# Group numbers kept as int16, four a turn with one of them unused

**Profile.** The page is one execution under the profiler, slowest core; times in us unless marked ns, Lnnn a source line. Parts: engine busy times, 40 slices in busy tenths (PEclk is TensorE's granted clock), DMA queues, the critical chain, the costliest instruction groups (busy, mean ns, idle before and its releaser), DMA issues.

```text
span 794.7 us, 15933 instructions
## 1 busy us (share of the span) xinstructions
PE 591.4 (74%) x4430; PEld 482.6 (61%) x4431; DVE 427.4 (54%) x1283; ACT 260.7 (33%) x657; POOL 373.5 (47%) x455
## 2 busy tenths in 40 slices
PE   0156699999977786977879778889997782667871
PEld 0145266667765676876778677667775551567760
DVE  6755867777753344543445434446776631355550
ACT  0013055555532233322334323454543130222220
POOL 6422687777704200057721200077744577066763
PEclk9975599999999888888999888999998766698895
DMA  7999515556404833368444433322210442443410
GB/s 239 321 278 336 148 41 131 132 130 164 119 4 75 295 90 98 93 168 287 139 124 118 117 89 89 107 73 80 80 33 0 183 168 106 130 129 110 112 52 0
DMA packets 126765, 103.07 MB, mean 130 GB/s; under 512 B 10213, under 2 KB 115842, under 8 KB 125936
## 3 DMA queue, kind: packets, MB, share of 16 engines
q10 hardware_dynamic: 58480, 37.39, 16.8%
q1 hardware_dynamic: 54608, 35.00, 15.6%
q0 software_dynamic: 13648, 30.32, 12.2%
HBM read 49.82 MB, written 48.58 MB: 124 GB/s over the span
## 4 chain that ended last, share of the span: by engine, by line
PE 52%; issue 14%; DVE 13%; DMA 7%; POOL 5%; ACT 3%; ACTq 2%; DVEq 1%; SPq 0%; POOLq 0%
PE psum L1328 10%; PE psum L1361 9%; DVE arena L309 4%; PE psum L1310 4%; PE psum L1343 4%; PE psum L1217 3%; POOL slots_f L514 3%; PE psum L1327 3%; DMA rows<-slots 3%; PE psum L1360 2%; PE psum L1411 2%; PE psum L1226 2%; DMA stage<-token_rows 2%; PE psum L1200 2%; ACTq L892 2%
## 5 line engine op out<-in xcount | busy, mean ns | idle before, releaser
L1328 PE MATMUL psum<-arena,leaf_place 128*128 x504 | 128.5, 342 | 0.0
L1361 PE MATMUL psum<-arena,leaf_place 128*128 x504 | 125.4, 336 | 0.0
L454 POOL DMA_INDIRECT slots<-token_rows,dest x96 | 106.0, 1104 | 36.9 <-issue 29.0
L458 POOL DMA_INDIRECT sort_then_gather<-sorted_out,dest x64 | 60.6, 947 | 100.1 <-DMA sorted_out<-leaf_place 72.9
L1327 PE MATMUL psum<-arena,hot 96*128 96x136 bf16 x252 | 61.4, 244 | 57.9 <-issue 56.6
L737 DVE TENSOR_SCALAR low<-psum 128x21 bf16<-128x21 f32 x84 | 15.8, 188 | 152.0 <-PE psum L1328 151.8
L1310 PE MATMUL psum<-eye,rows 128*128 128x128 f32 x252 | 74.8, 303 | 23.7 <-DMA rows<-slots_f 17.2
L1361 PEld LDWEIGHTS psum<-arena,leaf_place 128*128 128x128 f32 x504 | 88.2, 219 | 5.6
L1328 PEld LDWEIGHTS psum<-arena,leaf_place 128*128 128x128 f32 x504 | 87.8, 218 | 6.3
L521 POOL DMA_INDIRECT out<-leaf_place,arena x63 | 61.9, 983 | 46.3 <-DVE leaf_place L757 29.5
L309 DVE TENSOR_TENSOR arena<-arena 128x480 f32<-128x480 f32 (+14 forms) x210 | 72.3, 427 | 11.1 <-ACT arena L935 10.8
(11 more groups left out here) (198 smaller groups left out, 1243.6 us busy)
## 6 DMA issues: line engine op xcount, KB each, us to landing
rows<-slots SPq DMA_DIRECT2D x63, 192.0 KB
sorted_out<-leaf_place ACTq DMA_DIRECT2D x63, 192.0 KB, 2.1
slots_f<-unused_row ACTq DMA_DIRECT2D x6, 1349.2 KB
slots<-unused_row ACTq DMA_DIRECT2D x8, 1008.0 KB
arena<-in_w POOLq DMA_DIRECT2D x16, 272.0 KB, 5.7
arena<-in_w POOLq DMA_DIRECT2D x16, 256.0 KB, 5.8
arena<-slots_f SPq DMA_DIRECT2D x21, 193.5 KB
slots<-unused_row ACTq DMA_DIRECT2D x1, 4032.0 KB
```

The source lines that it names most:

```text
L454: pool.indirect_dma_start(slots[r], bass.IndirectOffsetOnAxis(ap=dest[:, t, r:r + 1], axis=0), xn_all[:, t, :], None).then_inc(scattered[r ...
L458: pool.indirect_dma_start(to, None, sorted_out[r], bass.IndirectOffsetOnAxis(ap=at[:, tile, r % QKV:r % QKV + 1], axis=0)).then_inc(done, 16)
L1328: last = T.matmul(to, rowsT[b][:, t * P:(t + 1) * P], w1_v[:, bass.ds(g * COLS, COLS)], start=False, stop=True)
L1361: last = T.matmul(to, hidT[b][:, t * P:(t + 1) * P], w2_v[:, bass.ds(g * D, D)], start=False, stop=True)
```

**Old kernel.**

- median of 3 runs: 798.42 us (790.46 to 803.53)
- the profiled execution: 796.33 us, span 794.7 us
- TensorE (PE) busy: 591.4 us, 74% of the span
- VectorE (DVE) busy: 427.4 us, 54%
- GpSimd (POOL) busy: 373.5 us, 47%
- ScalarE (ACT) busy: 260.7 us, 33%
- mean granted TensorE clock: 0.864
- chain that ended last: PE 52%, issue 14%, DVE 13%, DMA 7%
- DMA: 103.07 MB, mean 130 GB/s

**Reference program.**

```
def _fff(x, nw, nb, w1, b1, w2, b2, act):
    node = jnp.zeros(x.shape[:2], dtype=jnp.int32)
    for _ in range(DEPTH):
        logit = jnp.einsum('bsd,bsd->bs', x, nw[node]) + nb[node]
        node = 2 * node + 1 + (logit > 0).astype(jnp.int32)
    leaf = node - NN
    h = act(jnp.einsum('bsd,bsdl->bsl', x, w1[leaf]) + b1[leaf])
    return jnp.einsum('bsl,bsld->bsd', h, w2[leaf]) + b2[leaf]
...
q, k, v = (_fff(xn, ..., relu) for each of the three trees)
att = softmax(q @ k.T / sqrt(D))
y = xn + att @ v
out = y + _fff(y, f_nw, ..., gelu)
```

**Modification.** The row of group numbers becomes int16 in place of int32 and is laid out as tree, turn, four numbers, of which the fourth is never used; every tree has room for one turn more than it needs. VectorE clears it once at the start and then writes the numbers into it with strides. In a passage of the loop TensorE now reads 16 values (32 bytes) that start 16 bytes after those of the passage before; before, it read 12 values (48 bytes) that started 24 bytes after. In the unrolled turns it reads four values of 2 bytes instead of three of 4 bytes.

```diff
--- before.py
+++ after.py
@@ -17,6 +17,7 @@
 FP32 = mybir.dt.float32
 BF16 = mybir.dt.bfloat16
 I32 = mybir.dt.int32
+I16 = mybir.dt.int16
 ACT = mybir.ActivationFunctionType
 ALU = mybir.AluOpType
 AXIS = mybir.AxisListType
@@ -44,6 +45,7 @@
 PIECES_F, ZERO_PARTS_F = 6, 112
 TRIO = 3
 TRIOS = SLOT_TILES // TRIO
+GPT = TRIO + 1
 W_PIECES = 8
 PARTS = 3
 B2_LEN = LPG * GROUPS * D
@@ -128,7 +130,7 @@
     group_hot = [sb("group_hot", [PARTS * GROUPS, QKV * P], BF16), sb("group_hot_f", [PARTS * GROUPS, P], BF16)]
     group_id = sb("group_id", [PARTS * GROUPS, 1])
     hot = [sb(f"hot_{b}", [PARTS * GROUPS, TRIO], BF16) for b in range(2)]
-    group_row = [sb("group_row", [1, QKV * P], I32), sb("group_row_f", [1, P], I32)]
+    group_row = [sb("group_row", [1, QKV, TRIOS + 1, GPT], I16), sb("group_row_f", [1, 1, TRIOS + 1, GPT], I16)]
     picked = sb("picked", [P, TPB, QKV * GROUPS])
 
     moments = picked[:, :, :].rearrange("p t w -> p (t w)")[:, 0:TILES * 6].rearrange("p (t m) -> p t m", m=6)
@@ -608,6 +610,8 @@
             dve.wait_ge(s["consts"], CONSTS)
             dve.wait_ge(s["root_in"], 32)
             step(V.tensor_scalar_mul(threshold[:, :], threshold[:, :], -1.0))
+            for row in group_row:
+                V.memset(row[:, :, :, :], 0)
             for t in range(TRIO + 1):
                 last = V.tensor_scalar(from_tile[:, t:t + 1], row_id[0:TRIO * PARTS * LPG, :], float(t * PARTS * LPG), None,
                                        ALU.is_ge)
@@ -639,7 +643,9 @@
                 V.tensor_scalar_min(group_colc[:, 0:trees], group_col[:, 0:trees], float(GROUPS - 1)).then_inc(
                     s["gcol_ready" + f], 1)
                 dve.wait_ge(s["grow_ready" + f], 1)
-                V.tensor_copy(group_row[1 if f else 0][:, :], bank(5, trees * P)[0:1, :])
+                V.tensor_copy(group_row[1 if f else 0][:, :, 0:TRIOS, 0:TRIO],
+                              bank(5, trees * P)[0:1, :].rearrange("p (r j) -> p r j", r=trees)[:, :, 0:SLOT_TILES].rearrange(
+                                  "p r (n t) -> p r n t", t=TRIO))
                 V.tensor_scalar(group_hot[1 if f else 0][:, :], bank(5, trees * P)[0:PARTS * GROUPS, :], group_id[:, :], None,
                                 ALU.is_equal).then_inc(s["group_ready" + f], 1)
 
@@ -1294,12 +1300,12 @@
 
             def groups_of(r, it, k, trios=1):
 
-                row = group_row[r // QKV]
-                at = (r % QKV) * P + (it * 2 + k) * TRIO
+                row = group_row[r // QKV].rearrange("p r n t -> p (r n t)")
+                at = ((r % QKV) * (TRIOS + 1) + it * 2 + k) * GPT
                 values = nc.values_load_multi_w_load_instructions(
-                    row[0:1, bass.ds(at, trios * TRIO)], engines=[mybir.EngineType.PE], min_val=0, max_val=GROUPS - 1,
+                    row[0:1, bass.ds(at, trios * GPT)], engines=[mybir.EngineType.PE], min_val=0, max_val=GROUPS - 1,
                     skip_runtime_bounds_check_because="a count of groups, limited to the last one")[1]
-                return [values[n * TRIO:(n + 1) * TRIO] for n in range(trios)]
+                return [values[n * GPT:n * GPT + TRIO] for n in range(trios)]
 
             def leaf_rows_t(r, it, k, tiles=range(TRIO)):
                 b, turn = turn_of(r, it, k)
```

**Predicted.** TensorE was taken to bound the leaf stages, pausing to read group numbers. Shorter pauses (40 us) and a steadier clock (43 us), less some 8 us, took 75 from 798: 723 us, 703 to 765 in 8 of 10 cases.

**After the run.** Run time went up by 15.4%.

The changed kernel took 916.63 us (median of 4 runs, 913.95 to 919.23) against 800.79 us for the kernel before (median of 4 runs): a ratio of 1.154, with a 95% interval of 1.141 to 1.166. It is slower by some 116 us. The profiled execution took 918.95 us with a span of 917.3 us, 122.6 us more than the span before.

The account below looks back on a forecast made before the run.

Parts of the forecast that it names:

- Where it bounds: Head of each leaf-stage loop passage: TensorE sets the pace, standing 56.6 us before first products while it reads group numbers.
- The alternation of long and short pauses as an effect of the start address: Heads of passages: aligned runs come in wide pieces, about 0.54 us; starts 8 bytes past come value by value, 3.0 us.
- The clock, second term: TensorE's work after a long pause: without the pause the granted clock stays up, saving 16 times 2.7 us, 43 us.
- The rival: Group-number reads: 2-byte numbers come one by one even aligned, 4 us pauses in 36 passages, about 900 us; slower had 0.15.
- The sum: Whole kernel: 83 us gained on the path, some 8 us taken back, so 798 less 75, 723 us.
- The first term: Heads of loop passages: with every start aligned, 16 pauses shrink from 3.0 to about 0.5 us, saving 40 us.
- The 8 us taken back for GpSimd: Last tree: GpSimd's three scatters a turn cost 2.95 us, as much as TensorE's turn, and transfers come closer; some 8 us lost.
- The small costs: Two memsets, the unused fourth value and the single loads of the last turns: under 2 us together.

**Why the prediction was wrong.**

The prediction was 723 us, faster; the change took 916.63 us, slower.

**The main cause.** TensorE's instruction stream reads 2-byte values one after the other, even from an aligned start, at 0.23 us each. A passage of the loop reads 16 of them with one instruction of some 4.4 us, and TensorE stands for 3.7 us on average in every passage, where before only every second passage had a long pause, of 3.0 us for 12 values. The same table in int32, with the same layout and the same 16 values, took 749.03 us, with reads of 1.4 us and pauses of 0.9 us. That type alone is 168 us. The kernel before with nothing but its table in int16 took 863.48 us, and in the fourth to the ninth passage of its first tree the reads of twelve values took 3.4 to 3.5 us, from starts at a multiple of 16 bytes and off it alike.

**Where it bounds: right.** The prediction put the cost at the head of each passage of TensorE's loop over two turns, where TensorE waits for nothing but its own reads of the group numbers. There the idle time went from 56.6 to 136.1 us.

**The alternation of long and short pauses as an effect of the start address: right, for 4-byte values.** Int32 values pause 0.9 us for sixteen when every start is a multiple of 16 bytes, and 3.9 us when the same table is moved by 8 bytes (749.03 and 921.79 us for the kernels).

**The step that failed.** It is "16 pauses shrink from 3.0 to about 0.5 us, 40 us". It carried what the trace had shown of 4-byte values over to 2-byte values; no row of the kernel before had a 2-byte read in it. In place of sixteen long pauses and twenty short ones, 1.5 us on average, came thirty-six long ones, 3.7 us on average. In the four trees TensorE's idle time grew by 73.7 us.

**The clock, second term: right in its mechanism, with the sign turned.** The prediction took back 43 us because without long pauses the clock would stay up. With them in every passage it fell in every passage: in one, 4.1 us at a granted clock of 0.58, then 3.4 us at 1.00, then the pause. TensorE's work in the trees took 44.5 us more. With the table in int32 and pauses of 0.9 us the clock stood at 1.00 through a passage, and the same work took 5.8 us in place of 7.4 to 8.6. The Trainium skill, in "TensorE: Matmul & The Clock Gate", Part 1, states that the gate follows how busy TensorE has been and has two levels, 1.2 and 2.4 GHz; these windows agree.

**The rival: right in mechanism, near in size, and given too small a chance.** "2-byte numbers are read one by one even when aligned", pauses of 4 us in all 36 passages and about 900 us, with a chance of 0.15. Measured were 3.7 us on average and 916.63 us. The 900 us is lower than the prediction's own terms give: 36 pauses of 4 us are 88 us more than the 56 of before, and a lower clock in twenty more passages, at 2.7 us each, is 54 us, which makes 940. That it came near the measured time is in part luck. The diff held the warning: it changed two things, start and type, and the trace spoke for one.

**The sum would have been too large even with wide reads.** With the int32 table the kernel gained 49 us, not 75. The first term was put at 40 us, and TensorE's idle time before the first product of a turn fell by 27.6, from 56.6 to 29.0 us: the pause for 16 aligned values is 0.9 us and not the 0.5 us that 12 aligned values showed, so the twenty short pauses of before grew too. The clock's term was put at 43 us, and TensorE's busy time fell by 32.0, from 591.4 to 559.4 us. It took 2.7 us for each of the sixteen passages after a long pause, from one window, but the next of them cost only 1.7 us more than 5.75 us, at a granted clock of 0.78:

```profile
300.90:308.50 7.60, 7.42 (x50) 6.80 (x50) 3.32 (x14) 2.10 (x7) 0.00 (x0) 0.78 0.22 59
```

**The 8 us taken back for GpSimd: about right in total for the int32 table, with a term left out.** There the last tree's stretch took 72.9 us against 66.0 in the v tree, and the chain that ended last holds GpSimd's scatters to the output, with this on its page:

```profile
PE 45%; DVE 14%; issue 13%; DMA 11%; POOL 9%; ACT 4%; DVEq 1%; ACTq 1%; SPq 0%; POOLq 0%
PE psum L1334 7%; PE psum L1367 6%; POOL out L523 5%; DMA rows<-slots 4%; DVE arena L311 4%; PE psum L1223 4%; POOL slots_f L516 3%; PE psum L1316 3%; DMA stage<-token_rows 3%; PE psum L1349 3%; PE psum L1417 2%; PE psum L1232 2%; PE psum L1333 2%; PE psum L1206 2%; DVE path L602 2%
```

The prediction priced the three scatters of a turn by their busy time, 2.95 us. In a passage of the last tree they follow each other every 1.29 us, with 0.30 us between them, so that a turn costs 3.9 us and a passage 7.7, and VectorE waits for a scatter to land before it can write the next results:

```profile
681.00 0.98 POOL L523 DMA_INDIRECT out<-leaf_place,arena  x1 [0.30 <-issue]
...
681.87 0.56 DVE L763 TENSOR_TENSOR leaf_place<-psum,arena 128x384 f32<-128x384 f32 x1 [2.35 <-DMA out<-leaf_place,arena]
...
682.29 0.98 POOL L523 DMA_INDIRECT out<-leaf_place,arena  x1 [0.30 <-issue]
683.58 0.98 POOL L523 DMA_INDIRECT out<-leaf_place,arena  x1 [0.30 <-issue]
```

The last tree's passages average 7.6 us there, those of the v tree 6.7. So by these rows GpSimd sets the pace of the last tree with the int32 table; no kernel was run that takes the scatters away. In the changed kernel GpSimd waits more than before (75.2 us ahead of the scatters in place of 46.3), so nothing is bound by it there.

**The small costs: about right.** They were put under 2 us. VectorE's busy time moved by 0.5 us for the two memsets and the strided copy. The 24 reads for single turns took 0.98 us or more in place of 0.77 or more, and TensorE's idle time before the first products outside the heads of the loop went from 1.0 to 3.0 us.

**What to carry to other kernels.**

A read of values into registers can stand on the critical path although no engine is busy with it and the wait is put down to "issue": look for such a wait ahead of the first product of a loop's passage, for whether it changes with the address, and for the TENSOR_LOAD record of the line that reads, which has the length of the read. What a trace shows of such reads holds for the type and the start that were read: change one of the two at a time, and keep a table of numbers for registers in 4-byte values with every run at a multiple of 16 bytes and four values or a multiple of four long (749 us), rather than make it smaller (917 us) or leave every second start askew (798 us). A pause of 3 us or more on TensorE here cost 1.7 to 2.8 us again in the work after it, by the clock.

**What the runs showed of the hardware.**

- Fewer bytes cost more time: 32 aligned bytes as sixteen 2-byte values took a read of 4.4 us and paused TensorE 3.9 us, 64 aligned bytes as sixteen 4-byte values 1.4 us and 0.9 us.
- One by one, a value costs 0.23 us, from pauses of 2.95 us for 12 and 3.87 us for 16 and from reads of 3.46 and 4.37 us; the 4-byte values off a multiple of 16 bytes keep the same pace, a read of 4.41 us and a pause of 3.92 us for 16. The Trainium skill, in "Runtime: NRT & Kernel Launch", Instruction fetch mechanics, gives about 200 ns a register for TENSOR_LOAD, and says that this holds even in bulk; the page speaks of registers loaded from HBM, and the table here lies in SBUF. The reads one by one are near that figure. The aligned 4-byte ones are not: by it sixteen would take an estimated 3.2 us, and they took 1.10 to 1.54 us.
- Aligned 4-byte values come four at a time, as far as the lengths show: the shortest reads were 0.33 us for 4 values, 0.86 us for 12 and 1.10 us for 16, some 0.25 us for each four more. A read of three 4-byte values took 0.77 us at its shortest, at a multiple of 16 bytes and off it, so the fourth, unused value more than halves the time where the values have 4 bytes. With 2 bytes it adds to it: 0.98 us for four, 0.75 us for three.
- Starts at a multiple of 16 bytes are enough for the 4-byte values: in the kernel before the third passage of the first tree starts 48 bytes in, which is no multiple of 32; its read took 1.16 us and paused TensorE 0.18 us.
- The same read took longer in the middle of the first tree than in its first passage: 4.37 us against 3.81 us for sixteen 2-byte values, 1.41 us against 1.12 us for sixteen aligned 4-byte ones. What makes the difference stays open.
